# K's halves and sum one step later, x ahead of K in the first steps, and rounding from step 7 in a fused attention and FFN kernel

### What is the reference?

```python
# X is (2, 1024, 512)
xn = layernorm(X)
Q, K, V = split(xn @ W_in.T + b_in, 3)
Q, K = rope(Q, 256), rope(K, 256)
A = sum over tokens of (K / max(norm(K), 1e-12)) * V
s = (A * Q) @ W_out.T + b_out + xn
gate = silu((xn @ fp8(gate_w)) * gate_scale)
up = (xn @ fp8(up_w)) * up_scale
g = silu(((gate * up) @ fp8(down_w)) * down_scale)
out = X + s * g
```

### Which lines change?

- K's high half (`k_high`), low half (`k_low`) and sum (`add_k`) of a tile come two steps behind its K tile, not one. In step 2, tile 0's are done.
- In the first four steps (`EARLY = 3`) the loop has another order: VectorE takes K and then works on x's tiles ahead; no weight is rounded; the transposes of tile t + 1 stand between the products of K's tile t.
- K's tile 0 has its products with the high weight first and those with the low weight last; in other tiles those with x's low half come last. The semaphore `xt_ready` is split in two for the halves.
- `scale_up` and `quantise` of the first blocks move to steps 6 and 7 and later; four blocks after the K loop are split in two and two.
- Tiles 0 to 5 (before: 1 to 5) are normalised by VectorE; their `shift`, used only near the end, is made by one VectorE instruction (`late_shift`) and not by GpSimd one by one.
- GpSimd rotates K's tile 0 before the first `norms`. The loads of Q's weight and the gate's and up's first piece change places.

```diff
--- before.py
+++ after.py
@@ -48,15 +48,17 @@
 NX = 8
 NKH = 4
 LAG = 3
-
-ROUND_K = [0, 0, 1, 0, 1, 0, 1, 0, 1, 0, 0, 0, 1, 1, 1, 1]
-ROUND_POST = [4]
+BY_DVE = 6
+EARLY = 3
+
+ROUND_K = [0, 0, 0, 0, 0, 0, 0, 1, 1, 1, 0, 1, 1, 1, 1, 1]
+ROUND_POST = [2, 2]
 ROUND_GU = [2, 0, 2, 2, 2, 2, 2, 0, 2, 0, 2, 0]
 ROUND_Q = [0, 2, 0, 2]
 ROUND_END = [4]
 POST = NT + len(ROUND_POST)
 ROUND = ROUND_K + ROUND_POST + ROUND_GU + ROUND_Q + ROUND_END
-UP_K = [0, 1, 1, 0, 1, 0, 0, 1, 0, 0, 0, 1, 1, 1, 1, 2]
+UP_K = [0, 0, 0, 0, 0, 0, 1, 1, 1, 1, 0, 1, 1, 1, 1, 2]
 UP_POST = [2, 2, 0, 0]
 UP_GU = [1, 1, 2, 2, 2, 2, 0, 2, 0, 2, 0, 0]
 UP_Q = [1] * KC
@@ -209,12 +211,14 @@
         stats_ready = sem("stats_ready")
         rstd_ready = sem("rstd_ready")
         shift_ready = sem("shift_ready")
+        late_shift_ready = sem("late_shift_ready")
         xn_by_act = sem("xn_by_act")
         xn_by_dve = sem("xn_by_dve")
         xn_hi_ready = sem("xn_hi_ready")
         xn_lo_ready = sem("xn_lo_ready")
         turned = sem("turned")
-        xt_ready = sem("xt_ready")
+        xt_hi_ready = sem("xt_hi_ready")
+        xt_lo_ready = sem("xt_lo_ready")
         a_full = sem("a_full")
         b_full = sem("b_full")
         gram_full = sem("gram_full")
@@ -279,7 +283,7 @@
 
         def normal_by_dve(t):
 
-            return 1 <= t <= 5
+            return t < BY_DVE
 
         def wait_normal(eng, t):
 
@@ -379,7 +383,6 @@
             load_x(2)
             load_x(3)
             load_row(bk_row, b_k, bk_landed)
-            load_piece(("g", 0))
             sp.dma_start(cost, cos_t).then_inc(table_t_landed, 16)
             sp.dma_start(sint, sin_t).then_inc(table_t_landed, 16)
             load_x(4)
@@ -387,10 +390,11 @@
             for dst, src in ((gs, gate_s), (us, up_s), (bq, b_qc), (bv, b_vc)):
                 sp.dma_start(dst[:, :], src).then_inc(small_landed, 16)
             load_x(6)
+            load_piece(("q", 0))
+            load_x(7)
+            load_piece(("g", 0))
+            load_x(8)
             load_piece(("u", 0))
-            load_x(7)
-            load_piece(("q", 0))
-            load_x(8)
             load_x(9)
             sp.dma_start(wv[:, :, :], w_v.rearrange("(m p) e -> p m e", p=P)).then_inc(wv_landed, 16)
             for t in range(10, NT):
@@ -441,7 +445,6 @@
             def rsqrt_var(t):
                 pool.wait_ge(pool_done, add_epsilon(t))
                 pool.tensor_tensor(rstd[:, t:t + 1], veps[:, t:t + 1], mhalf[:, 0:1], ALU.pow).then_inc(rstd_ready, 1)
-                shift_of(t)
 
             def norms(t):
 
@@ -452,7 +455,10 @@
                 if c < NT:
                     pool.wait_ge(pool_done, added)
                     pool.tensor_tensor(roots[:, :, c], roots_in[:, :, c], mhalf[:, :], ALU.pow).then_inc(rstd_ready, 1)
-                    shift_of(c)
+                    if normal_by_dve(c):
+                        pool.wait_ge(rstd_ready, c + 1)
+                    else:
+                        shift_of(c)
                 else:
                     pool.tensor_tensor(krn[:, t:t + 1], ksq[:, t:t + 1], mhalf[:, 0:1], ALU.pow)\
                         .then_inc(rstd_ready, 1)
@@ -466,7 +472,8 @@
                     pool.wait_ge(table_t_landed, 32)
                 else:
                     pool.wait_ge(k_rotated, 2 * t)
-                    pool.wait_ge(k_added, t)
+                    if t >= 2:
+                        pool.wait_ge(k_added, t - 1)
                 pool.wait_ge(k_ready, t + 1)
                 k = kk[:, t % NK, 0:ROT].rearrange("p (a f) -> p a f", a=2)
                 c = cost[:, t % TPB:t % TPB + 1, :].broadcast_to([P, 2, HALF])
@@ -530,8 +537,10 @@
 
             for t in range(TPC):
                 rsqrt_var(t)
-            for t in range(NT):
-                if t:
+            rotate_k(0)
+            norms(0)
+            for t in range(1, NT):
+                if t >= 2:
                     rotate_k(t - 1)
                 norms(t)
             rotate_k(NT - 1)
@@ -561,7 +570,7 @@
                     nc.scalar.activation(xn_hl[:, t % NX, 0, :], x_in[:, t % TPC, :], ACT.Copy)\
                         .then_inc(xn_hi_ready, 1)
                     return
-                act.wait_ge(shift_ready, t + 1)
+                act.wait_ge(shift_ready, t - BY_DVE + 1)
                 act.wait_ge(stats_ready, t + 1)
                 nc.scalar.activation(xn_hl[:, t % NX, 0, :], x_in[:, t % TPC, :], ACT.Identity,
                                      bias=shift[:, t:t + 1], scale=rstd[:, t:t + 1]).then_inc(xn_hi_ready, 1)
@@ -569,14 +578,11 @@
                 nc.scalar.activation(x_in[:, t % TPC, :], x_in[:, t % TPC, :], ACT.Identity,
                                      bias=shift[:, t:t + 1], scale=rstd[:, t:t + 1]).then_inc(xn_by_act, 1)
 
-            def evacuate_turned(t, h0=0, h1=2):
+            def evacuate_turned(t):
                 act.wait_ge(turned, t + 1)
                 j, c = t // TPC, (t % TPC) * P
-                for h in range(h0, h1):
-                    xt = xt_hi if h == 0 else xt_lo
-                    last = nc.scalar.activation(xt[:, j, :, c:c + P], turn[:, h, :, :], ACT.Copy)
-                if h1 == 2:
-                    last.then_inc(xt_ready, 1)
+                nc.scalar.activation(xt_hi[:, j, :, c:c + P], turn[:, 0, :, :], ACT.Copy).then_inc(xt_hi_ready, 1)
+                nc.scalar.activation(xt_lo[:, j, :, c:c + P], turn[:, 1, :, :], ACT.Copy).then_inc(xt_lo_ready, 1)
 
             def sum_squares(kind, k):
 
@@ -602,7 +608,7 @@
 
                 hi, _ = split_of(kind)
                 act.wait_ge(scale_ready, SPLIT.index(kind) + 1)
-                act.wait_ge(split_squares_ready, {"k": 1, "q": 5, "o": 9}[kind])
+                act.wait_ge(split_squares_ready, {"k": 2, "q": 6, "o": 10}[kind])
                 for k in range(k0, k1):
                     nc.scalar.activation(hi[:, k, :], raw_of((kind, 0))[:, k, :], ACT.Copy,
                                          scale=scl[:, SC[kind]:SC[kind] + 1]).then_inc(w_hi_ready, 1)
@@ -682,7 +688,8 @@
                 act.wait_ge(xf_landed[t % TPC], 16 * (t // TPC + 1))
                 if t == 0:
                     wait_converted(act, ("o", 0))
-                    act.wait_ge(shift_ready, NT)
+                    act.wait_ge(shift_ready, NT - BY_DVE)
+                    act.wait_ge(late_shift_ready, 1)
                 if t >= TPC:
                     act.wait_ge(y_ready, t - TPC + 1)
                 nc.scalar.activation(xb[:, t % TPC, :], xf[:, t % TPC, :], ACT.Identity, bias=shift[:, t:t + 1],
@@ -694,30 +701,41 @@
 
             sum_squares("k", 0)
             xn_high(0)
-            evacuate_turned(0, 0, 1)
-            weight_high("k", 0, 1)
-            evacuate_turned(0, 1, 2)
-            weight_high("k", 1, KC)
+            sum_squares("k", KC - 1)
+            evacuate_turned(0)
+            weight_high("k")
             xn_high(1)
+            evacuate_turned(1)
             xn_high(2)
-            evacuate_turned(1)
-            for t in range(NT):
+            for t in range(EARLY):
+                square_k(t)
+                if t == 2:
+                    k_high(0)
+                evacuate_turned(t + 2)
+                xn_high(t + LAG)
+            square_k(EARLY)
+            k_high(EARLY - 2)
+            evacuate_turned(EARLY + 2)
+            xn_high(EARLY + LAG)
+            sum_squares("q", 0)
+            for t in range(EARLY + 1, NT):
                 if t + LAG < NT:
                     xn_high(t + LAG)
                 scale_up(blocks_of(UP, t))
                 square_k(t)
-                if t:
-                    k_high(t - 1)
+                k_high(t - 2)
                 if t + 2 < NT:
                     evacuate_turned(t + 2)
-                if 3 <= t < 3 + KC:
+                if 4 <= t < 3 + KC:
                     sum_squares("q", t - 3)
                 if 10 <= t < 10 + KC:
                     weight_high("q", t - 10, t - 9)
-            k_high(NT - 1)
+            k_high(NT - 2)
             for m in range(KC):
                 take_q(0, m)
                 scale_up(blocks_of(UP, NT + m))
+                if m == 0:
+                    k_high(NT - 1)
             for j in range(NCH):
                 gate_up(j)
                 if j + 1 < NCH:
@@ -783,7 +801,7 @@
                 if name[0] == "f":
                     dve.wait_ge(squares_ready, 2 * KC * (int(name[1]) + 1))
                 else:
-                    dve.wait_ge(split_squares_ready, {"k": 1, "q": 5, "o": 9}[name])
+                    dve.wait_ge(split_squares_ready, {"k": 2, "q": 6, "o": 10}[name])
                 dve.tensor_reduce(ssqp[:, cols], ssq[:, cols, :], AX_X, ALU.add).then_inc(ssqp_ready, 1)
 
             def take_sums(dst, name, mul, add):
@@ -815,6 +833,13 @@
                     dve.wait_ge(w_hi_ready, KC * SPLIT.index(kind) + k + 1)
```

(92 more changed lines are left out.)

### What did one profiled run look like?

How to read it: one execution, slowest core, us unless ns; L and a number is a source line. 1 busy time by engine, 2 the same in 40 slices (tenths; PEclk the granted TensorE clock), 3 DMA queues, 4 the chain that set the end, 5 groups by cost and what they waited for, 6 DMA issues and landing times.

```text
span 457.3 us, 5802 instructions
## 1 busy us (share of the span) xinstructions
PE 431.8 (94%) x2082; PEld 201.2 (44%) x2090; DVE 247.6 (54%) x401; ACT 215.7 (47%) x395; POOL 180.6 (39%) x212
## 2 busy tenths in 40 slices
PE   1759999999998999899999999999999999999997
PEld 1324454444543444344444444444444444444444
DVE  5866888875978995855345201434640134454215
ACT  4578787864666756761344341023435111354310
POOL 3488788875742336716100091220006413000641
PEclk9998999999998999999999999999999999999999
DMA  8852128005112322023200000140000006000002
GB/s 276 273 195 110 27 66 231 1 2 183 36 58 92 102 84 92 1 92 103 82 1 0 1 1 0 48 137 1 1 0 1 0 1 183 1 0 0 2 0 94
DMA packets 15581, 29.50 MB, mean 65 GB/s; under 512 B 1728, under 2 KB 1984, under 8 KB 15552
## 3 DMA queue, kind: packets, MB, share of 16 engines
q1 hardware_dynamic: 15552, 29.12, 19.2%
HBM read 24.92 MB, written 4.19 MB: 64 GB/s over the span
## 4 chain that ended last, share of the span: by engine, by line
PE 62%; ACT 2%; DVE 1%; issue 1%; DVEq 0%; ACTq 0%
PE ring_b L1182 24%; PE ring_a L1182 21%; PE ring_b L1254 9%; PE ring_b L1253 8%; ACT yy L598 1%; ACT wd L614 1%; ACT wo_hi L585 1%; DVE wd L878 0%; DVE msum L874 0%; PE sums L1166 0%; DVE yy L1040 0%; DVE yy L1044 0%; DVE wu L878 0%; DVE ssqp L787 0%; DVEq L873 0%
## 5 line engine op out<-in xcount | busy, mean ns | idle before, releaser
L661 ACT ACTIVATE work<-ring_a,ngs 128x512 f32<-128x512 f32 x48 | 33.0, 687 | 115.1 <-PE ring_a L1182 115.0
L1182 PE MATMUL ring_b<-xt_hi,wu 128*128 128x512 f16 x192 | 73.3, 382 | 0.1
L1182 PE MATMUL ring_a<-xt_lo,wg 128*128 128x512 f16 x192 | 73.3, 382 | 0.0
L1182 PE MATMUL ring_b<-xt_lo,wu 128*128 128x512 f16 x192 | 73.2, 382 | 0.0
L1182 PE MATMUL ring_a<-xt_hi,wg 128*128 128x512 f16 x192 | 73.2, 381 | 0.0
L1254 PE MATMUL ring_b<-wd,fu 128*128 128x512 bf16 x192 | 72.8, 379 | 0.4
L1253 PE MATMUL ring_b<-wd,fu 128*128 128x512 bf16 x184 | 69.7, 379 | 1.5 <-ACT wd L614 1.5
L976 DVE TENSOR_TENSOR fu<-work,fu 128x512 f16<-128x512 f32 x36 | 24.9, 693 | 63.8 <-ACT fu L667 63.8
L1011 DVE TENSOR_TENSOR raw<-ring_b,ds_row 128x512 f32<-128x512 f32 x16 | 10.9, 690 | 70.4 <-PE ring_b L1254 70.4
L1182 PE MATMUL ring_b<-fu 128*128 128x512 f16 x192 | 45.3, 387 | 0.0
L493 POOL TENSOR_TENSOR qtmp<-x_in,cosf 128x512 f32<-128x512 f32 x4 | 6.1, 1529 | 96.9 <-ACT x_in L640 96.9
(11 more groups left out here) (142 smaller groups left out, 790.7 us busy)
## 6 DMA issues: line engine op xcount, KB each, us to landing
x_in<-x SPq DMA_DIRECT2D x16, 256.0 KB, 2.7
raw<-x SPq DMA_DIRECT2D x16, 256.0 KB, 2.7
out<-yy SPq DMA_DIRECT2D x15, 256.0 KB, 2.1
raw<-gate_w SPq DMA_DIRECT2D x3, 1024.0 KB, 7.3
raw<-up_w SPq DMA_DIRECT2D x3, 1024.0 KB, 5.3
raw<-down_w SPq DMA_DIRECT2D x3, 1024.0 KB, 5.1
raw<-w_qk_t SPq DMA_DIRECT2D x4, 256.0 KB, 4.1
raw<-w_qk_t SPq DMA_DIRECT2D x1, 1024.0 KB, 5.3
```

Of the source, the lines that this page charges most:

```text
L661: nc.scalar.activation(silu_g[:, n % 2, :], ring_a[a % NA][:, :], ACT.Silu, scale=ngs[:, i:i + 1])\
L1182: last = pe.matmul(dst, lhs, rhs, start=start and n == 0, stop=stop and n == len(terms) - 1)
```

### What were the times without the change?

| what | before |
|---|---|
| median of 3 runs | 460.04 us (459.19 to 460.67) |
| the profiled execution | 459.05 us, span 457.3 us |
| mean granted TensorE clock | 0.992 |
| TensorE (PE) busy | 431.8 us, 94% |
| VectorE (DVE) busy | 247.6 us, 54% |
| ScalarE (ACT) busy | 215.7 us, 47% |
| GpSimd (POOL) busy | 180.6 us, 39% |

### What was expected?

TensorE was taken to bound the kernel, so only its idle or slow time could be saved. 4.5 + 1 + 0.5 - 0.8 = 5.2 us turned 460.0 into 454.8 us, range 451.5 to 458.8 us.

### Did it help?

Run time went down by 1.8%.

The changed kernel took 451.74 us (451.24 to 452.08, 4 runs) beside 459.65 us for the kernel before in the same session: a ratio of 0.9824, 95% interval 0.9803 to 0.9845, or 7.9 us less. The profiled execution has a span of 449.3 us instead of 457.3 us.

The account below looks back on a forecast made before the run.

Parts of the forecast that it names:

- Idle time ahead of the transposes: TensorE's 6.57 us of waits for ScalarE's eviction before the transposes of tiles 2 to 5: about 4.5 us back.
- Tile 0: K's tile 0: products with the high weight begin as ScalarE writes it, low ones last; about 1 us saved.
- The clock: Shorter pauses may keep TensorE's clock up in 32 to 40 us: 0.5 us counted of about 1.7 us lost.
- What was to be given back: GpSimd's early rotation may cost 0.5 to 1 us, rounding near 140 us half a microsecond either way; 0.8 us off.
- the risk: Loads and GpSimd's chain stop the denser start, postponed rounding lengthens the 140 us stretch: about 462 us.

### Why was the prediction right, and where its sizes were not?

The prediction was 454.8 us with a range of 451.5 to 458.8 us; the changed kernel took 451.74 us (451.24 to 452.08), 7.9 us less than before, against 5.2 us forecast. That is inside the range by 0.2 us only. The direction and most of the mechanism were right; three of the four terms of the sum were mis-sized, all to the cautious side, so nothing made up for them.

**The main cause.** K's high half, low half and sum now come two steps behind the K tile and not one. With this part alone undone in the changed kernel, it took 458.36 us, 6.6 us more; with it alone put on the kernel before, that took 456.27 us, 3.3 us less. In the undone kernel ScalarE stood 1.65 and 1.66 us for GpSimd's rotation of K, with the eviction of the turned x directly behind. In the kernel before the engines held each other up in a ring, as the timelines of VectorE and ScalarE there show:

```profile
...
26.69 0.75 DVE L904 SCALAR_TENSOR_TENSOR fu<-work,roots,fu 128x512 f16<-128x512 f32 x1 [1.66 <-ACT fu L629]
...
29.81 0.63 ACT L561 ACTIVATE fu<-x_in 128x512 f16<-128x512 f32 x1 [2.19 <-DVE x_in L763]
...
```

VectorE waited 1.66 us for K's high half from ScalarE before it could take the next K tile and normalise the next x, and ScalarE then waited 2.19 us for that x. ScalarE was late with this high half not for the rotation, which had just ended (25.76 us, the high half began at 25.95 us), but for the weight's rounding and the square ahead of it in its list (1.7 us from 24.21 us on); it waited for the rotation only at 37.15 us (1.12 us). One step later the rotated K is long ready (at 19.8 us for a high half at 23.54 us in the changed kernel), and neither engine waits for it. With the lag alone VectorE did not wait for a high half there, and ScalarE waited 0.51 us for its x.

**Idle time ahead of the transposes.** Of 6.57 us of TensorE's waits for the eviction the prediction gave back 4.5 us. Measured: all four went, and three other waits of 0.92, 0.71 and 0.55 us stand in the K steps, 2.18 us in all, so 4.4 us came back. This term was right. Its reason was right in part: it named the rounding, the square and the high half ahead of the eviction without weighing them, and left out that VectorE waited for the high half. The rounding moved later by itself took 3.1 us off the early waits but changed nothing that reaches the end (459.01 us beside 459.27 us), while the lag of K's halves did. The transposes inside the K tile are worth 1.2 us: with them behind the tile again the kernel took 452.90 us.

**Tile 0.** Forecast about 1 us, measured 1.9 us in the trace. With the old order of the products back the kernel took 453.52 us, 1.8 us more. The first product no longer waits for its low weight (10.54 against 12.49 us). About half of that earlier start was not in the forecast: the scale of the K weight was ready 0.9 us sooner, at 9.49 instead of 10.39 us. Of this 0.6 us is x's first low half, which no longer stands between the sum of squares and its use in VectorE's list, and 0.3 us that the squares were summed sooner, one of them having moved to ScalarE. The 1.9 us of this pair of traces is less sure than the 1.8 us of the medians, whose runs do not overlap (451.24 to 452.08 and 453.18 to 454.28 us): the four products with the low weight took 1.03 us in the trace of the changed kernel, but 1.89 and 1.86 us in those of two kernels with the same tile 0 (the one with the transposes behind the tile and the one with the lag undone).

**The clock.** Forecast 0.5 us, measured 1.6 us. The gram (the product of K and x) at the slow and at the full rate, from TensorE's timeline of the kernel before:

```profile
...
34.71 3.98 PE L1182 MATMUL ring_b<-fu 128*128 128x512 f16 x12
...
41.57 2.75 PE L1182 MATMUL ring_b<-fu 128*128 128x512 f16 x12
...
```

In the kernel before, after 2.94 us of waiting, the first gram's twelve products took 3.98 us and not 2.75 us, and from the transposes ahead of it to that gram were 0.80 us and not 0.45 us (1.23 + 0.35 = 1.6 us, against the next gram and its transposes); the granted clock of 32 to 40 us was 0.79, a mix of the 1.2 and the 2.4 GHz level. In the changed kernel it is 1.00 and the twelve take 2.76 us. With the lag alone it is 1.00 too, so the lag by itself brings this whole term. The prediction had computed this loss (1.7 us) and then counted a third of it. The Trainium skill's page "TensorE: Matmul & The Clock Gate", section "What's actually happening", says that the rate follows how busy TensorE has recently been; by that rule the shorter waits and the clock go together, and the two traces agree.

**What was to be given back.** The prediction took off 0.8 us for GpSimd's longer chain in the early steps and for the postponed rounding at the stall behind the K tiles. Behind the K tiles nothing of this is seen: from the sum over the tokens, which follows the last K tile, to the end are 333.4 us against 333.7 us, and TensorE's two late waits for a sum of weight squares are 2.28 and 0.54 us against 2.22 and 0.55 us. Ahead of it the tiles ran every 3.03 us although VectorE was busy 3.74 of 4 us (in 20 to 24 us). The postponed rounding does show in the K steps, inside the idle term: ahead of the eviction that TensorE waits 0.55 us for at 50.17 us, ScalarE has the two preparing instructions of a block (from 46.70 to 47.83 us). And the risk was real: the rounding's new lists with the lag on the kernel before made the second of the late waits 3.63 us, with a slow stretch of TensorE behind it, and that kernel took 458.51 us, 2.2 us more than with the lag alone.

**The sum as measured** in the traces: 4.4 (idle) + 1.9 (tile 0) + 1.6 (clock) = 7.9 us, with nothing taken off beyond the 0.55 us that is already in the idle term.

What stays open: the lag is worth 3.3 us alone and 6.6 us inside the whole change. One trace each gives the time from the first product of K's tile 0 to the transposes of tile 7: 34.3 us in the kernel before, 31.5 us with the lag alone, 30.3 us with the lag and the later rounding, 27.7 us in the changed kernel, and 33.8 us in the changed kernel with the lag undone. (The slow products of tile 0 make each uncertain by up to 0.9 us.) So the other parts shorten the early steps on top of the lag and bring little without it (0.9 us in the medians, 458.36 beside 459.27 us). VectorE's order and the rounding were not undone by themselves in the changed kernel, so how the last 2.6 us split among the order of the early steps, tile 0 and the rest is not shown.

### What carries over to other kernels?

Where two engines pass work to each other and a third slow one stands between them, ask for each instruction that waits on the third: what stands behind it in the list, and who needs that? One step more of lag for the side product can be worth more than any cut in work. A change measured alone (3.3 us) and undone (6.6 us) can differ by a factor of two; make both runs before giving each part its share. And a gain at the start is only a gain when the waits behind it do not grow: read the trace to its end. When idle time in front of TensorE is counted, add the slow products behind it at their measured length.

### What did the runs show of the hardware?

VectorE's instruction on a 128x1024 tile with both inputs in SBUF took 1.23 us, and 2.00 to 2.08 us in the three cases in which a GpSimd instruction had begun 0.16 to 0.43 us before it (the kernel before with the lag and the later rounding); begun first, it kept its 1.23 us, and GpSimd's took 1.50 us instead of 1.16 us. The three cost VectorE 2.5 us at one place, of which 1.1 us reached the sum that TensorE waited for. The Trainium skill's page "SBUF — State Buffer", section "Who interferes with whom", says that a VectorE instruction with two SBUF inputs contends with a GpSimd one that reads SBUF, and that issue order decides who blocks; these rows agree in both orders.

A wait of about 2.2 us did not always bring TensorE's clock down. Behind the first late wait for a sum it fell in the kernel before (2.22 us; 0.63 in the four us from 142 us on) and with the lag alone (2.22 us; 0.91 in 125 to 145 us), and it stayed at 1.00 with the lag and the later rounding (2.21 us). Each fall cost about 1.7 us: behind the 3.63 us wait of that last kernel eight products came 0.43 us apart and not 0.22 us. Whether this reaches the end depends on what stands behind it: with the lag alone the next wait took it up.

The first products of K's tile 0 are slow even where the windows show a granted clock of 1.00: in the changed kernel four took 1.91 us from 12.69 us on, and four took 1.03 us from 14.99 us on, while the column reads 1.00 in 12 to 16 us. It did not tell of this; the products' own durations do.
